# Rotary products of the query/key stage: one VectorE pass into SBUF, and the sum taken from SBUF

**Profiler page.** The page is one execution under the profiler, slowest core; times in us unless marked ns, Lnnn a source line. Parts: engine busy times, 40 slices in busy tenths (PEclk is TensorE's granted clock), DMA queues, the critical chain, the costliest instruction groups (busy, mean ns, idle before and its releaser), DMA issues. The chain is left out here.

```text
span 2001.9 us, 39903 instructions
## 1 busy us (share of the span) xinstructions
PE 1815.7 (91%) x12356; PEld 1050.3 (52%) x12356; DVE 1517.1 (76%) x2940; ACT 1149.7 (57%) x1691; POOL 1471.9 (74%) x871
## 2 busy tenths in 40 slices
PE   3849989999599999999999999999999999599978
PEld 2625653333255555565555555555555555256656
DVE  8324459999788888878888778888788788688841
ACT  3425342222477777777777777777777777322133
POOL 4260017777699899899899899899899899655421
PEclk8879989999899999999999999999999999799989
DMA  4223415456488889888888888888888888500001
GB/s 139 95 95 149 137 47 169 155 167 218 147 156 181 196 181 185 189 184 179 185 183 182 185 184 178 191 184 183 184 184 182 190 185 178 130 1 1 1 6 37
DMA packets 714151, 295.29 MB, mean 148 GB/s; under 512 B 619264, under 2 KB 678658, under 8 KB 714064
## 3 DMA queue, kind: packets, MB, share of 16 engines
q1 hardware_dynamic: 674784, 245.23, 55.5%
q10 hardware_dynamic: 37248, 46.14, 6.5%
q0 software_dynamic: 2048, 3.15, 0.6%
HBM read 102.39 MB, written 58.85 MB: 81 GB/s over the span
## 5 line engine op out<-in xcount | busy, mean ns | idle before, releaser
L1179 POOL TENSOR_TENSOR probs_lo<-probs 128x1024 bf16<-128x1024 f32 x512 | 958.2, 1901 | 81.8 <-DMA probs_t_lo<-probs_lo 53.5
L1147 ACT ACTIVATE probs<-scores,neg_max 128x1024 f32<-128x1024 f32 x512 | 588.6, 1150 | 266.6 <-DVE neg_max L1073 230.6
L1073 DVE CUSTOM_DVE_ANT_0 scores<-score_ps,bias_tab 128x1024 f32<-128x1024 f32 x512 | 624.8, 1221 | 119.8 <-issue 113.4
L996 PE MATMUL score_ps<-k_hi_hi,q_hi_lo 128*128 128x512 bf16 x1024 | 393.3, 384 | 24.0 <-DVE ident_bf L1133 18.1
L997 PE MATMUL score_ps<-k_lo_lo,q_hi_lo 128*128 128x512 bf16 x1024 | 391.4, 382 | 0.0
L1005 PEld LDWEIGHTS turn_ps<-ident_bf,probs 128*128 128x128 bf16 x4096 | 272.5, 98 | 148.0 <-issue 27.2
L1005 PE MATMUL turn_ps<-ident_bf,probs 128*128 128x128 bf16 x4096 | 315.2, 220 | 21.5 <-ACT probs L1147 21.5
L1024 PE MATMUL pv_ps<-probs_t_hi,v_hi_lo 128*128 128x512 bf16 x1024 | 262.9, 380 | 10.9 <-DVE share L1113 7.5
L1154 ACT COPY probs_t_hi<-turn_ps 128x1024 bf16<-128x1024 bf16 x256 | 255.8, 999 | 20.9 <-PE turn_ps L1005 17.1
L843 PE MATMUL proj_ps<-xn_t,wqk 128*128 128x512 f32 x512 | 233.6, 609 | 13.2 <-DVEq L807 7.4
L750 POOL TENSOR_TENSOR qk_parts<-rotated,qk_parts 128x1024 bf16<-128x1024 f32 x64 | 135.9, 2126 | 124.0 <-ACT qk_parts L744 123.2
(11 more groups left out here) (221 smaller groups left out, 2393.0 us busy)
## 6 DMA issues: line engine op xcount, KB each, us to landing
qk_parts<-qk_parts ACTq DMA_DIRECT2D x64, 512.0 KB, 3.4
q_hi_lo<-qk_parts SPq DMA_DIRECT2D x128, 128.0 KB, 2.7
k_hi_hi<-qk_parts SPq DMA_DIRECT2D x128, 128.0 KB, 2.7
k_lo_lo<-qk_parts SPq DMA_DIRECT2D x128, 128.0 KB, 2.8
v_hi_lo<-v_parts SPq DMA_DIRECT2D x64, 256.0 KB, 3.2
bias_tab<-bias_by_distance SPq DMA_DIRECT2D x16, 960.0 KB, 6.6
probs_t_lo<-probs_lo SPq DMA_TRANSPOSE x512, 3.3
v_parts<-cos_tables ACTq DMA_DIRECT2D x12, 512.0 KB
```

What stands on the lines that cost most here:

```text
L996: pe.matmul(o[:, cs[c]], QS[s][:, q], KS[s][:, cs[c]], start=True, stop=False)
L1073: v.tensor_tensor_reduce(SB[n % 2][:], sp_[n % 2][:], TB[s][:, j:j + S], -1.0, 3.0e38, ALU.add, ALU.min, neg_max[:, n % 16:n % 16 + 1]).th ...
L1147: act.activation(PR[n % NP][:], SB[n % 2][:], ACT.Exp, bias=neg_max[:, m:m + 1], scale=-1.0, accum_out=row_sum[:, m:m + 1]).then_inc(exped, 1)
L1179: g.tensor_tensor(LQ[n % NL][:], PR[n % NP][:], PRB[n % NP], ALU.subtract).then_inc(low_made, 1)
```

**Old kernel.**

| What | Measured |
|---|---|
| Profiled execution | 2003.61 us, its span 2001.9 us |
| Query/key stage, first matmul to last rounding on GpSimd | 281.5 to about 529 us |
| Busy in the 50 us from 400 us on | PE 48.69, VectorE 47.89, GpSimd 37.35 us |
[...]
| Two matmul records of a job after one another | 0.43 us apart, 8 records a job |
| GpSimd in the stage | 64 rests of 2126 ns, 32 gathers of 1019 ns, 8 passes of 1894 or 2355 ns |
| VectorE, idle ahead of the sine pass | 17.0 us in the whole stage |

**Reference program.**

```python
xn = _layernorm(x)
qkv = (xn @ qkv_w.T).reshape(B, S, 3, H, D)
def _rope(t, c, s):
    t1, t2 = t[..., :d2], t[..., d2:]
    return concatenate([t1 * c - t2 * s, t1 * s + t2 * c], axis=-1)
q, k = _rope(q, c, s), _rope(k, c, s)      # c, s: cosine and sine of position * frequency
scores = einsum('bhqd,bhkd->bhqk', q, k) * SCALE
```

**Change tried.** The two tables become one tile, in which cosine and sine stand in the order of the four PSUM banks. One pass of 2048 columns multiplies the whole PSUM buffer by it into an SBUF tile, twice the size of the old cosine tile. TensorE may refill the buffer after this pass (`turned`); before, it waited for the sum (`pair`). The sum reads both its operands from SBUF.

```diff
-    t1 = [sb(f"rope_cos{i}", [P, 2, CH]) for i in range(2)]
+    t1 = [sb(f"rope_products{i}", [P, 2, 2, CH]) for i in range(2)]
...
         v.wait_ge(qk_ready, gi * NJ + (j + 1))
-        v.tensor_tensor(q4[:, :, 1, :], q4[:, :, 1, :], SIN[:, :, cs], ALU.mult).then_inc(turned, 1)
-        v.tensor_tensor(t1[s][:], q4[:, :, 0, :], COS[:, :, cs], ALU.mult).then_inc(turned, 1)
+        v.tensor_tensor(t1[s][:].rearrange("p k w c -> p (k w) c"), pp[s][:],
+                        K.ROT[:, :, :, cs].rearrange("p k w c -> p (k w) c"), ALU.mult).then_inc(turned, 1)
 
         v.wait_ge(lo_ready, gi * NJ + max(j, 1))
-        v.wait_ge(turned, gi * (2 * NJ) + 2 * (j + 1))
-        v.tensor_tensor(rq[r][:], q4[:, :, 1, :], t1[s][:], ALU.add).then_inc(pair, 1)
+        v.wait_ge(turned, gi * NJ + (j + 3))
+        v.tensor_tensor(rq[r][:], t1[s][:, :, 1, :], t1[s][:, :, 0, :], ALU.add).then_inc(pair, 1)
...
-        act.wait_ge(pair, gi * NJ + (j + 3))
+        act.wait_ge(pair, gi * NJ + (j + 1))
...
-                v.nop().then_inc(pair, 1)
+                v.nop().then_inc(turned, 1)
...
-                        pe.wait_ge(pair, gh * (2 * NJ) + (r * NJ + j + 1))
+                        pe.wait_ge(turned, gh * (2 * NJ) + (r * NJ + j + 1))
...
-                K.COS, K.SIN = sb0("cos_tables", [P, 2, S]), sb0("sin_tables", [P, 2, S])
+                K.ROT = sb0("rope_tables", [P, 2, 2, S])
+                K.COS, K.SIN = K.ROT[:, :, 0, :], K.ROT[:, :, 1, :]
```

More of the change, by code:

```diff
@@ L144, in prepare @@
     NW = NT - NV
-    vw = [(K.COS, K.SIN)[i // 2][:, i % 2, :].bitcast(BF16).rearrange("p (h a d) -> p h a d", a=2, d=DH) for i in range(4)]
+    vw = [K.ROT[:, i // 2, i % 2, :].bitcast(BF16).rearrange("p (h a d) -> p h a d", a=2, d=DH) for i in range(4)]
     vb_ready, vb_hi, vb_lo, vb_wr = sem("vb_ready"), sem("vb_hi"), sem("vb_lo"), [sem(f"vb_wr{s}") for s in range(4)]
@@ L695, in project @@
     gath, mixed, mix_ready, g0_ready = sem("gathered"), sem("moe_scaled"), sem("mix_ready"), sem("g0_ready")
-    COS, SIN = K.COS, K.SIN
     wqk, wqk_in = K.wqk, K.wqk_in
-    t1 = [sb(f"rope_cos{i}", [P, 2, CH]) for i in range(2)]
+    t1 = [sb(f"rope_products{i}", [P, 2, 2, CH]) for i in range(2)]
     rq = [sb(f"rotated{i}", [P, 2, CH]) for i in range(4)]
@@ L728, in rope @@
         cs = slice(c * CH, c * CH + CH)
-        q4 = pp[s][:].rearrange("p (k w) c -> p k w c", w=2)
         v.wait_ge(qk_ready, gi * NJ + (j + 1))
-        v.tensor_tensor(q4[:, :, 1, :], q4[:, :, 1, :], SIN[:, :, cs], ALU.mult).then_inc(turned, 1)
-        v.tensor_tensor(t1[s][:], q4[:, :, 0, :], COS[:, :, cs], ALU.mult).then_inc(turned, 1)
+        v.tensor_tensor(t1[s][:].rearrange("p k w c -> p (k w) c"), pp[s][:],
+                        K.ROT[:, :, :, cs].rearrange("p k w c -> p (k w) c"), ALU.mult).then_inc(turned, 1)
         v.wait_ge(lo_ready, gi * NJ + max(j, 1))
-        v.wait_ge(turned, gi * (2 * NJ) + 2 * (j + 1))
-        v.tensor_tensor(rq[r][:], q4[:, :, 1, :], t1[s][:], ALU.add).then_inc(pair, 1)
+        v.wait_ge(turned, gi * NJ + (j + 3))
+        v.tensor_tensor(rq[r][:], t1[s][:, :, 1, :], t1[s][:, :, 0, :], ALU.add).then_inc(pair, 1)
     def hi_part(act, gi, j):
         s = j % 4
-        act.wait_ge(pair, gi * NJ + (j + 3))
+        act.wait_ge(pair, gi * NJ + (j + 1))
         act.wait_ge(qk_wr[s], gi * (DMA * NJ // 4) + (DMA * (j // 4) + 1))
```

**Forecast.** VectorE was taken to bound the old kernel where the change acts, TensorE close behind; a three-engine loop would then add 43 us and expert passes about 11 us: 1999 + 54 = 2053 us, range 2036 to 2080 us.

**Effect.** Change in run time: +2.4%.

The changed kernel takes 2045.37 us (median of 8 runs, 2042.99 to 2052.06); the kernel before, beside it, 1998.37 us (8 runs, 1993.11 to 2002.49). The ratio is 1.024, with a 95% interval of 1.0224 to 1.0255: 47 us slower. The profiled execution took 2048.51 us, with a span of 2046.7 us.

What follows compares the result with a forecast made beforehand.

Steps and rivals of the forecast that it cites:

- VectorE as the bound of the stage: Rope stage before the change: three VectorE passes fill the 3.70 us job with 3.67 us; TensorE needs 3.4 us.
- The hold-up itself: New sum, both operands in SBUF: waits until GpSimd's pass is over, then needs about 1.08 us.
- The loop of three engines: Sum, ScalarE with handovers, GpSimd's rest: period 1.17 + 2.12 + 1.08 = 4.37 us, 0.67 us more, 43 us in 64 jobs.
- GpSimd's expert passes: Eight GpSimd passes in the same loop: may add 1 to 2 us each, about 11 us.
- a sum that is not held up: TensorE's 3.45 us a job sets the stage, 0.25 us less in 64 jobs: 1983 us; faster by over 0.5%: 0.07.

**Why the prediction was right, and where a term was off.**

**The main cause.** The kernel became 47 us slower because the sum of the two products now reads both its operands from SBUF, and the sum then stands still while GpSimd takes its rest from SBUF: a median of 2.14 us in place of 1.22 us. With the sine product sent to SBUF as the only edit, the kernel took 2047.9 us, 1.0246 times the kernel before, as slow as with the whole change (2045.37 us, 1.024 times). With the whole change but GpSimd's pass cut to a sixteenth (a kernel that leaves out most of the low parts), it took 1989.32 us, slightly faster than the kernel before (1996.46 us in the same comparison). The kernel before with the same cut stayed at its old time: 1999.86 us in one run.

**VectorE as the bound of the stage: right.** Three passes of about 1.22 us filled a period of 3.70 us. The one product pass measured 2.28 us, and with GpSimd's pass cut short, so that most sums are not held, the stage runs below the old period: (515.1 - 290.9) / 63 = 3.56 us, the expert passes' hold-ups included.

**The hold-up itself: right, in kind and size.** It was read from a different place of the old trace, where a small VectorE instruction with two SBUF operands took 2.48 us beside GpSimd and 0.42 us elsewhere. The new sum ends 1.08 us behind GpSimd's pass (402.68 and 403.76 us), the figure that was forecast. The traces show the same with GpSimd's pass there and not there: 1.23 us with GpSimd idle (the first sum, at 288.22 us), 2.14 us behind a rest under way, which reads SBUF, and 1.22 us again once the rest is short. With GpSimd's pass in four pieces a sum that started at 407.11 us was overtaken by pieces that started from 407.68 us on, and ended at 411.30 us, so in that run the earlier start did not decide. Why the sum waits, and what lets it through, was not shown.

**The loop of three engines: right.** Sum, rounding on ScalarE, rest on GpSimd and then the next sum were put at 4.37 us. From the second job to the 48th the sums start every (494.00 - 291.68) / 46 = 4.40 us: 0.70 us above the old period. The fence has the last of these starts, and the later lines of the changed kernel's timeline on which the next paragraph rests.

```profile
494.00 2.13 DVE L734 TENSOR_TENSOR rotated<-rope_products 128x1024 f32<-128x1024 f32 x1
...
507.19 1.22 DVE L734 TENSOR_TENSOR rotated<-rope_products 128x1024 f32<-128x1024 f32 x1
...
508.34 1.05 ACT L742 CAST qk_parts<-rotated 128x1024 bf16<-128x1024 f32 x1 [6.67 <-DMA qk_parts<-qk_parts]
...
510.65 2.04 DVE L734 TENSOR_TENSOR rotated<-rope_products 128x1024 f32<-128x1024 f32 x1
...
553.88 3.15 DVE L734 TENSOR_TENSOR rotated<-rope_products 128x1024 f32<-128x1024 f32 x1
...
559.26 2.12 DVE L734 TENSOR_TENSOR rotated<-rope_products 128x1024 f32<-128x1024 f32 x1
...
560.27 2.87 POOL L782 TENSOR_TENSOR moe_rows<-moe_rows,coef_moe 128x1024 f32<-128x1024 f32 x1
...
561.42 1.05 ACT L742 CAST qk_parts<-rotated 128x1024 bf16<-128x1024 f32 x1 [3.31 <-DVE rotated L734]
...
563.11 2.12 POOL L748 TENSOR_TENSOR qk_parts<-rotated,qk_parts 128x1024 bf16<-128x1024 f32 x1
...
563.62 2.68 DVE L734 TENSOR_TENSOR rotated<-rope_products 128x1024 f32<-128x1024 f32 x1
...
568.54 2.12 DVE L734 TENSOR_TENSOR rotated<-rope_products 128x1024 f32<-128x1024 f32 x1
```

**The term that was mis-sized: GpSimd's expert passes.** They were forecast, without a working, to add 1 to 2 us each, about 11 us. The last 16 steps, in which seven of them start (the eighth starts after the last of these sums), take (568.54 - 494.00) / 16 = 4.66 us; over 4.40 us that is 4 us in all. One reason is that a pass runs beside ScalarE's rounding, so that only its end delays the next rest. The rounding from 561.42 us was over at 562.47 us; with the pass in its way the rest began at 563.11 us, 0.64 us behind it, where a rest with no pass ahead of it began 0.09 us behind (403.87 + 1.05 to 405.01 us). The step behind such a pass takes 4.92 us (563.62 to 568.54), one without a pass 4.36 us (559.26 to 563.62), and one behind the longer kind of pass 5.38 us (553.88 to 559.26): 0.6 or 1.0 us more. The other reason is chance: ScalarE once waited 6.67 us for a store, until 508.34 us, so that GpSimd had no rest to take when the sum at 507.19 us started. That sum took 1.22 us, and its step 3.46 us (507.19 to 510.65). The smaller term accounts for 7 of the 8 us between the forecast 2053 us and the measured 2045.37 us.

**The rival, a sum that is not held up, at 1983 us: refuted here,** but its price was nearly right. It is what the kernel does when GpSimd's pass is short: 1989.32 us, with 7.6 us of that in the sums that the expert passes still hold. The price came from 3.45 us of TensorE a job; in that run a step without a hold-up took 3.46 us (294.34 - 290.88, the first two sums), but VectorE's two passes filled it: VectorE waited for TensorE once, before the first job. That the two numbers are so close is luck.

**What to carry to other kernels.**

Before a VectorE instruction is turned from PSUM to SBUF operands, look at what GpSimd does at that time: with one operand in PSUM the sum took 1224 or 1225 ns in all 64 jobs beside a GpSimd that was busy three quarters of the time, with both in SBUF it took a median of 2139 ns. The price is not only the wait: here GpSimd works on what the held instruction makes, so that the wait closed a loop, and the period became the sum of three engines' times, 4.40 us. Look in the old trace for an instruction with the same kind of operands beside a busy GpSimd, however small: here one that took 2.48 us in place of 0.42 us showed the hold-up beforehand.

**What the runs showed that was not expected.**

Cutting GpSimd's pass into four pieces gave VectorE its turn in some jobs and not in others: sums between 1.22 and 4.21 us in one run, and 2038.14 us against 2045.37 us. Which rule passes the turn on between pieces of 0.63 us is left open.

The gathers that GpSimd issues are held up by the sum, but do not hold it up. In the changed kernel they take 1827 ns instead of 1019 ns, since they start behind the rest, when the sum has its turn: one from 402.83 us, while the sum ran to 403.76 us. It was over at 404.65 us, before the next rest began at 405.01 us, so it cost nothing. With GpSimd's rest cut to a sixteenth a gather that was under way first (401.30 us) and the sum that started 0.39 us later took their normal 1.02 and 1.23 us. The expert passes wait for the sums as well: 2879 and 3093 ns in the changed kernel, in place of 1894 and 2355 ns.
